# Eight pairs of graphs written out in place of a loop over two pairs

**Profile.** How to read it: one execution, slowest core, us unless ns; L and a number is a source line. 1 busy time by engine, 2 the same in 40 slices (tenths; PEclk the granted TensorE clock), 3 DMA queues, 4 the chain that set the end, 5 groups by cost and what they waited for, 6 DMA issues and landing times.

```text
span 466.4 us, 7783 instructions
## 1 busy us (share of the span) xinstructions
PE 417.9 (90%) x2608; PEld 350.7 (75%) x2608; DVE 346.5 (74%) x842; ACT 257.8 (55%) x526; POOL 147.9 (32%) x141
## 2 busy tenths in 40 slices
PE   1736699999998999999998999999998999999991
PEld 1734698679886998689877897689877997689580
DVE  1267955599857986699858986699848986699744
ACT  3227463376717575477717574567727574665523
POOL 1361002431443242332443242432443142531222
PEclk9965889999999999999999999999999999999996
DMA  7950047010842048100832057100922063000101
GB/s 243 333 212 23 2 132 252 23 46 2 295 134 70 2 158 271 46 25 2 315 110 67 0 188 239 45 22 15 310 103 67 0 200 115 0 0 1 45 0 45
DMA packets 37123, 48.49 MB, mean 104 GB/s; under 512 B 1520, under 2 KB 18416, under 8 KB 36976
## 3 DMA queue, kind: packets, MB, share of 16 engines
q1 hardware_dynamic: 37104, 48.25, 31.0%
HBM read 44.05 MB, written 4.19 MB: 103 GB/s over the span
## 4 chain that ended last, share of the span: by engine, by line
PE 81%; DVE 6%; issue 4%; DMA 3%; ACT 3%; POOL 1%; SPq 0%; DVEq 0%; POOLq 0%; ACTq 0%
PE ps L303 16%; PE ps L304 15%; PE ps L305 15%; PE ps L320 12%; PE ps L406 10%; PE ps L347 3%; PE ps L311 3%; DMA adjT<-in_adjT 2%; PE ps L327 2%; PE ps L399 2%; PE ps L442 1%; PE ps L357 1%; DMA adjN<-in_adjN 1%; DVE w2l L1014 1%; POOL rstd L1072 1%
## 5 line engine op out<-in xcount | busy, mean ns | idle before, releaser
L303 PE MATMUL ps<-sig_h,w2h 128*128 128x256 f32 x320 | 94.9, 297 | 1.5 <-DVE w2l L1014 1.5
L304 PE MATMUL ps<-sig_l,w2h 128*128 128x256 f32 x320 | 91.6, 286 | 0.0
L305 PE MATMUL ps<-sig_h,w2l 128*128 128x256 f32 x320 | 91.4, 286 | 0.0
L507 ACT ACTIVATE xN<-xN,shift,rstd 128x128 f32<-128x128 f32 x64 | 26.4, 484 | 83.4 <-DVE shift L723 83.4
L1072 POOL TENSOR_TENSOR rstd<-rstd,neg_half 128x4 f32<-128x4 f32 x32 | 47.4, 1482 | 71.6 <-DVE rstd L718 71.6
L320 PEld LDWEIGHTS ps<-yd,adjT 128*128 128x128 f32 x512 | 61.0, 199 | 8.0 <-issue 3.9
L320 PE MATMUL ps<-yd,adjT 128*128 128x128 f32 x512 | 61.4, 283 | 4.2 <-DMA adjT<-in_adjT 2.5
L303 PEld LDWEIGHTS ps<-sig_h,w2h 128*128 128x128 f32 x320 | 61.5, 192 | 4.1 <-issue 4.1
L304 PEld LDWEIGHTS ps<-sig_l,w2h 128*128 128x128 f32 x320 | 61.3, 192 | 0.0
L305 PEld LDWEIGHTS ps<-sig_h,w2l 128*128 128x128 f32 x320 | 61.3, 192 | 0.0
L406 PE MATMUL ps<-em,msg 128*128 128x512 f32 x128 | 57.4, 592 | 0.0
(11 more groups left out here) (129 smaller groups left out, 939.6 us busy)
## 6 DMA issues: line engine op xcount, KB each, us to landing
adjN<-in_adjN SPq DMA_DIRECT2D x16, 1024.0 KB, 5.6
adjT<-in_adjT SPq DMA_DIRECT2D x16, 1024.0 KB, 7.3
xT<-in_xT SPq DMA_DIRECT2D x16, 256.0 KB, 5.6
xN<-in_xN SPq DMA_DIRECT2D x16, 256.0 KB, 2.8
out<-mixed SPq DMA_DIRECT2D x16, 256.0 KB, 2.4
em<-in_w2T SPq DMA_DIRECT2D x1, 1088.0 KB, 11.2
gate_tiles<-in_staged SPq DMA_DIRECT2D x1, 640.0 KB, 10.8
first_weights<-in_first_weights SPq DMA_DIRECT2D x1, 128.0 KB, 2.1
```

The costliest lines, as they stand in the source:

```text
L303: nc.tensor.matmul(o, wh, parts[0], start=start, stop=False)
L304: nc.tensor.matmul(o, wh, parts[1], start=False, stop=False)
L305: return nc.tensor.matmul(o, wl, parts[0], start=False, stop=stop)
L507: i = nc.scalar.activation(out_[:, b, :], src[:, b, :], ACT.Identity, bias=sh[:, b:b + 1], scale=rs[:, b:b + 1])
```

**Timings so far.**

- device time, median of 3: 469.66 us (468.26 to 470.08)
- time of the profiled execution: 468.37 us
- its span: 466.4 us
- instructions in it: 7783
- TensorE matmuls busy: 417.9 us (90%), x2608
- VectorE busy: 346.5 us (74%)
- ScalarE busy: 257.8 us (55%)
- GpSimd busy: 147.9 us (32%)
- granted TensorE clock, mean: 0.965
- TensorE share of the chain that ended last: 81%

**Task.**

```python
adj_hat = adj + eye; d = sum(adj_hat, -1) ** -0.5
x = layernorm(x + relu((d[:, None] * adj_hat * d[None, :]) @ x @ W.T + b))
h = relu(bn1(conv1d(x.T, conv1_w)))                  # 1 tap
x_conv = relu(bn2(conv1d(h, conv2_w)) + x.T).T       # 17 taps
s = x @ w_se.T + b_se                                # 3 columns
A = exp(-squared_distances(s))                       # 512 x 512; the mask is the adjacency
x_nmp = (A * mask) @ relu(x @ w_msg.T + b_msg)
gi = concat(x_conv, x_nmp) @ w_ih.T + b_ih; gh = x @ w_hh.T + b_hh
r, z = sigmoid(gi_r + gh_r), sigmoid(gi_z + gh_z)
n = tanh(gi_n + r * gh_n)
out = layernorm(x + (1 - z) * n + z * x)
```

**Change tried.** The loop helper no longer opens a hardware loop. It calls the body eight times with the pair number as a Python integer, so that each awaited value and each address is a constant; the body's own text is unchanged. It is the same on all five engines.

```diff
-        def pair_loop(eng, body):
-
-            body(0, 0, first=True)
-            with eng.Fori(1, PAIRS - 2, 2) as pair:
-                body(pair, 1)
-                body(pair + 1, 0)
-            body(PAIRS - 1, 1, last=True)
+        def pair_loop(body):
+
+            for pair in range(PAIRS):
+                body(pair, pair % 2, first=pair == 0, last=pair == PAIRS - 1)
...
-            pair_loop(sync, body)
+            pair_loop(body)
...
-            pair_loop(pe, body)
+            pair_loop(body)
...
-            pair_loop(act, body)
+            pair_loop(body)
...
-            pair_loop(dve, body)
+            pair_loop(body)
...
-            pair_loop(pool, body)
+            pair_loop(body)
```

**After the run.** New time over old: 0.9971, so close to no change.

| | before | after |
|---|---|---|
| device time, median of 20 runs | 469.39 us (468.15 to 470.86) | 468.21 us (466.66 to 469.44) |
| time of the profiled execution | 468.37 us | 468.78 us |
| its span | 466.4 us | 467.0 us |
| instructions in it | 7783 | 7435 |

The ratio of the times is 0.9971, with a 95% interval of 0.9959 to 0.9984: the change gives 0.3%, or 1.4 us (0.7 to 1.9 us). That is clear of noise and smaller than half a per cent. The two profiled executions stand the other way round, 466.4 us before and 467.0 us after. A single execution of either kernel lies anywhere in a range of 2.7 to 2.8 us, so the span of one profile can't show this difference. The steps inside a profile can. One execution of the kernel before, among those measured beside the later variants, took 1993.08 us and is left out of every comparison.

What follows compares the result with a forecast made beforehand. TensorE was taken to bound the kernel, busy 50.62 of every 52.00 us. At best 0.08 us for each of six pairs, 0.5 us in all, came off, with code growth nearly free, giving 469.2 us, range 467.6 to 471.2 us.

Steps and rivals of the forecast that it cites:

- no measurable change: Whole kernel: 469.2 us, range 467.6 to 471.2 us, with a chance of 0.84 of staying within 0.5%.
- The gap is not made by the waits' form; constants take about 0.06 us off it.: TensorE's idle gap ahead of the next pair's first convolution: 1.14 us in looped pair 1, 1.08 us in written-out pair 0.
- At best 0.08 us for each of six pairs, 0.5 us in all.: Six loop pairs: steps between adjacency blocks shorten from 51.98 us towards 51.90 us, 0.1% of the time in all.
- The branch itself has nothing to give: Loop's way back to its start: removing it gains nothing, as TensorE is equally full there and inside one iteration.
- Doubling the code should cost close to nothing: Instruction fetch for four more pair bodies: almost no cost, as instruction transfers took 0.1% of DMA time on their larger queue.
- The rival: Four added bodies: late code on some engine stalls the path about 1 us each, about 473 us; chance of slower 0.07.

**Why the prediction was right, and which term it missed.**

**The verdict.** The prediction said no measurable change: 469.2 us, with a range of 467.6 to 471.2 us. The kernel went from 469.39 to 468.21 us, a ratio of 0.9971 (0.9959 to 0.9984). That is within half a per cent and within the range, and the kind of effect was right. "No measurable change" was not: the gain is clear of noise, about 1.4 us where the sum had 0.5 us. Part of the distance from 469.2 to 468.21 us is the start of the sum, the median of three runs before, 469.66 us, where twenty runs gave 469.39 us. And the handoff that the change shortens was not named; the size was taken from the difference between two steps.

**The main cause.** One handoff per pair on VectorE. The residual sum of the first layer waits for GpSimd's bias addition and for a load. In the loop, the register instruction that works out the load count stood between them and held the wait for GpSimd, so it ran only once GpSimd was done: the sum started 0.13 us after GpSimd's end. With constants the sum holds that wait itself and starts after 0.03 us, as it did already in the kernel before in pair 0, which was written out. This handoff lies on the way to TensorE's one gap per pair, which fell from 1.14 to 1.05 us. The step per pair, from one adjacency block on TensorE to the next, fell from 51.98 to 51.87 us. With VectorE alone written out it was 51.87 us too and the time 0.9978 of before (0.9960 to 0.9996); with the other four engines written out and VectorE looped, 51.95 us and 1.0003 (0.9987 to 1.0020). With all loops kept and only the wait for the load moved to an earlier instruction, the sum started after 0.03 us, the gap was 1.05 us and the step 51.89 us. So neither the loop nor the register comparison costs anything that the steps show; what stands between the awaited event and its user does. The steps show this; the device time of that last kernel, 0.9997 of before (0.9979 to 1.0014), does not.

The Trainium skill, "Perfetto Trace Analysis", section "Identifying Dependency Chains", says that instructions waiting on several engines may get extra wait instructions ahead of them. The compiled programs here agree, and the trace gives the price: with constants only, the sum started 0.10 us after GpSimd's end when the wait for GpSimd was the separate instruction, and 0.03 us when it was the sum's own. The same page's "DVE / Act Engine Instruction" section says that an instruction is pushed into a wait queue and waits there for its semaphores. 0.03 us against 0.10 us fits that, though no run here shows the queue itself.

**"The gap is not made by the waits' form; constants take about 0.06 us off it."** Right in kind. This is TensorE's gap ahead of the first convolution of a pair. It was there in pair 0 with constants (1.08 us) and is still there in every pair of the kernel after (1.04 to 1.07 us). The forecast took the gain from the difference of 1.14 and 1.08 us; what the gap lost is 0.09 us.

**"At best 0.08 us for each of six pairs, 0.5 us in all."** This term was too small: "at best" did not hold. It was the difference between the step out of pair 0 (51.90 us) and the five later steps (51.98 us). One step of one execution was too few for it: with the sum starting 0.03 us after GpSimd's end, as in pair 0 of the kernel before, that first step took 51.82 to 51.85 us in five other profiled executions, in one of them with all loops kept. Why it took 51.90 us in the kernel before is open. Measured: 0.61 us from the first adjacency block to the last and another 0.09 us in the gap behind the last, 0.7 us. The six shortened handoffs, at 0.10 us each, are 0.6 us of it.

**A term that was not in the sum.** Device time minus span was 2.02 us on average in the kernel before and 1.80 us in the changed one, 0.2 us less. It goes with VectorE's program: 1.81 us with VectorE alone written out and 1.80 us with all engines written out and the two waits exchanged, 2.05 us with VectorE alone looped and 2.03 us with the load and store queue alone written out, and 2.22 and 2.21 us in the two looped kernels in which the waits ahead of the sum were rearranged. What happens in that time no trace here shows; this is left open. Together the two terms make 0.9 us, or a ratio of 0.998, which lies in the measured interval. The remaining 0.5 us up to the measured 1.4 us has no row behind it. It may be chance in the twenty runs before: their mean is 469.43 us, while the 58 other runs of the same kernel, measured later beside the variants, have a mean of 468.95 us, 0.9 us above the 468.05 us of the changed kernel. As these are other batches, that is not shown.

**"The branch itself has nothing to give"** was right as far as the steps show: with four engines freed of it the time did not move, and with all branches kept and the one wait moved the step was 51.89 us, against 51.87 us with none. **"Doubling the code should cost close to nothing"** was right: instruction packets on the larger queue went from 10 to 21 and no step grew. The rival, new code arriving late with stalls of 1 us in four bodies, did not appear: no step of the kernel after is longer than 51.91 us.

**What to carry to other kernels.**

Where an instruction waits for two events, let it hold the wait for the late one itself, and put the early one, with any register work for its count, on an instruction before it that has time; then look at the compiled order, which here was not the order in the source. In this kernel loops, register waits and computed addresses did not need to be written out as such: look for register work that sits behind a wait on the chain. To judge a gain below half a per cent, compare distances between repeated events inside the profiles and leave the start out, as it can differ by more than the gain from run to run.

**What was not expected of the hardware.**

A wait instruction standing alone between GpSimd's end and VectorE's sum added 0.07 us (0.10 against 0.03 us), and a register instruction holding that wait 0.10 us (0.13 us), while a comparison with a register in the sum's own wait added nothing (0.03 us).

In the same early stretch, 21 to 28 us after the start, 32 matmuls took 3.84 us in the profiled execution of the kernel before and 5.46 us in that of the kernel after. The granted clock was 0.97 and 0.76, and TensorE had been idle for 2.47 and 3.33 us before them. In the longer case the clock fell between 22 and 23 us to 0.50, the lower of its two levels (1.2 GHz), and was back at 1.00 (2.4 GHz) by 26 us. In all eight profiled executions, of eight kernels, the idle time was 2.08 to 2.74 us in the three that took 3.84 us and 2.96 to 3.64 us in the five that took 5.46 or 5.47 us. This difference of 1.6 us is larger than what the change gives.

In the 20 runs of the changed kernel, the four with the highest mean clock, 0.970, were the shortest (466.66 to 467.02 us), and the five with the lowest, 0.963, took 468.59 to 469.01 us. In between the order is loose: the longest run, 469.44 us, had 0.965. The Trainium skill, "TensorE: Matmul & The Clock Gate", Part 1, says that the point at which the clock rises varies from run to run of one kernel. What differs between these traces in that stretch is a fall of the clock; that a differing rise moved the time, no run here shows.

The time outside the span differed by kernel and hardly within one: 1.75 to 1.84 us in all 20 runs of the changed kernel, 2.14 to 2.26 us in the twelve of the loop with exchanged waits.
